# A transformer layer with modulation: the first stage on TensorE and in another order, part of the value products moved into the attention

## The chip, the cores and the metric

The kernel runs on all eight cores of one Trainium2 chip. Each core computes one batch entry of 2048 rows by 1024 features; the cores exchange nothing. The metric is the device time of the slowest core in microseconds (us). Each engine of a core (TensorE or PE, VectorE or DVE, ScalarE or ACT, GpSimd or POOL, SyncE or SP) works through its own list of instructions in order and waits on semaphores that other engines or DMAs raise.

## The reference

For one batch entry x (2048 x 1024), c (1024) and wmod (1024 x 6144):

```
sa, ca, ga, sb, cb, gb = split(silu(c) @ wmod)          # six rows of 1024
h  = layernorm(x) * (1 + ca) + sa
h2 = layernorm(h) * ln_gamma + ln_beta                  # 16 heads of 64
attn = softmax(q k^T / 8) v @ Wo      with q, k, v = h2 @ Wq, Wk, Wv
x  = x + gate(ga) * attn
h  = layernorm(x) * (1 + cb) + sb
x  = x + gate(gb) * (int8-quantised h @ ternary weights)
```

## The kernel before, in words

The first stage forms the shift sa and the scale 1 + ca. SP loads the first 2048 columns of wmod as eight chunks of 1 MB into three buffers (L212), DVE multiplies each chunk by silu(c) and adds it to acc (L462, L466), and TensorE sums acc over the partitions with a matrix of ones (L740). SP then loads the first eight of the 16 tiles of x (128 rows each, 512 KB); tile i + 8 is loaded once tile i has left its buffer (L221).

The second stage is a loop over eight pairs of tiles. DVE takes statistics (L474 to L477), subtracts the mean and multiplies by 1 + ca (L496), multiplies by the root and adds sa with a running sum (L512, here called the shift pass). ACT squares (L378) and writes the second normalisation as bfloat16 (yr, L370); a DMA transposes it into x2T (L218). For each block b of four tiles DVE multiplies x2T by the gain (L530), TensorE multiplies the block by Wk and Wq of the first pair of heads (L761) and by Wv (L750: 32 value units in all, a unit being one tile by 512 columns of Wv, eight products of 512 columns), ACT copies the value units out (L387), DVE copies keys and queries and squares them (L540 to L548), TensorE sums the squares (L774) and DVE takes their maximum (L519, L522), from which a guard for the exponential is made.

The attention is a list of 64 half heads, called heads here. Each has eight steps. A step is a score product (L798, L799, two row groups side by side), one exponential of 128 x 1024 on ACT (L410), and two products with the values (L808). Beside them TensorE computes in each head one unit of keys or queries for the next pair of heads (`fill`, L826, eight products of 512 columns into bank 7) and one sum of squares (L836). In four heads of every eight ACT also computes a guard (three small activations, L395 to L399). In heads 8 to 39 DVE adds one chunk of another part of wmod (`mod_sum`, L590, L594); nine `spread` products in heads 16, 17, 18, 24, 25, 32, 33, 40, 41 (L848, L852) sum these over the partitions through bank 7, and DVE copies them out, for the gates with three more passes. In heads 42 to 49 DVE unpacks the ternary weights (L675, L678). POOL issues the loads of Wq and Wk (L289), of wmod (L309) and of the packed weights (L319). The last stage (output product, second normalisation, quantised product) is not touched.

Of the kernel before, what the change touches and what calls it, by code (L numbers as in the profile page):

```python
# [24 lines left out]
def build_nc():  # L25
# [25 lines left out]
    xt = sb("xt", [128, 8, D], F32, 32)  # L51
# [4 lines left out]
    wst = sb("wst", [128, 3, 2 * D], F32, 88)  # L56
# [14 lines left out]
    acc = sb("acc", [128, 2 * D], F32, 160)  # L71
# [7 lines left out]
    sq = sb("sq", [128, 512], BF16, 206.5)  # L79
# [31 lines left out]
    bst = small("bst", [128, 2, 2, 6], F32)  # L111
    mv1 = small("mv1", [128, 2, 2, 2], F32)
    lv1 = small("lv1", [128, 2, 2], F32)
    r1 = small("r1", [128, 2, 2], F32)
# [23 lines left out]
    assert cur[0] <= 206.5 * KB, cur[0] / KB  # L138
# [9 lines left out]
    d_w = [sem(f"d_w{i}") for i in range(3)]  # L148
    d_x = [sem(f"d_x{i}") for i in range(8)]
# [12 lines left out]
    s_e, s_const, s_one, s_acc, s_mod = sem("e"), sem("const"), sem("one"), sem("acc"), sem("mod")  # L162
    s_ca, s_sa = sem("ca"), sem("sa")
# [29 lines left out]
    def norms_before(u):  # L193
# [4 lines left out]
    PART = {1: 5, 2: 2, 3: 4, 4: 3}  # L198

    SPREAD = {16: (1, 0, 0), 17: (2, 0, 1), 18: (3, 0, 2), 24: (4, 1, 0), 25: (5, 1, 1),  # L200
              32: (6, 0, 0), 33: (7, 0, 1), 40: (8, 1, 0), 41: (9, 1, 1)}

    with nc.Block() as blk:

        @blk.sync
        def _(sy):
            sy.dma_start(cT[:, :], c_h.rearrange("o (k p) -> p (o k)", p=128),
                         allow_slow_non_contiguous=True).then_inc(d_c, 16)
            for i in range(8):
                if i >= 3:  # L210
# [3 lines left out]
            for i in range(8):  # L214
                sy.dma_start(xt[:, i, :], x_h[i * 128:(i + 1) * 128, :]).then_inc(d_x[i], 16)
            for i in range(NT):
                sy.wait_ge(s_y, i + 1)
                sy.dma_start_transpose(x2T[:, :, i * 128:(i + 1) * 128], yr[:, i % 3, :]  # L218
                                       ).then_inc(d_t[i % 3], 16)
                if i < 8:  # L220
                    sy.dma_start(xt[:, i, :], x_h[(i + 8) * 128:(i + 9) * 128, :]  # L221
                                 ).then_inc(d_x[i], 16)
# [57 lines left out]
        def _(g):  # L280
# [6 lines left out]
            def load_qk(p):  # L287
                for w, wh in enumerate((wq_h, wk_h)):
# [4 lines left out]
            g.wait_ge(d_x[0], 16)  # L293
# [6 lines left out]
            g.memset(vt0[:, :, :, 64:128], 1.0)  # L300
            g.wait_ge(s_acc, 8)
# [11 lines left out]
            g.wait_ge(s_vp, 32)  # L313
            g.dma_start(gbias[:, :], fb_h.partition_broadcast(128)).then_inc(d_fb, 16)
            for p in range(6):
                if p == 4:
# [3 lines left out]
                if 1 <= p < 5:  # L320
                    for kc in range(4):
                        mod_load(PART[p], kc, 8 * (p - 1) + kc)

                g.wait_ge(s_fp, 8 * p + 2)
                load_qk(p + 2)
                if 1 <= p < 5:
                    for kc in range(4, 8):
                        mod_load(PART[p], kc, 8 * (p - 1) + kc)

# [13 lines left out]
        def _(a):  # L343
# [4 lines left out]
            a.wait_ge(s_mod, 1)  # L348
            a.activation(ca1[:, :], bank2(2), AF.Identity, bias=onec[:, 0:1]).then_inc(s_ca, 1)
            for it in range(12):  # L350
                if it < 8:
                    g = it
                    a.wait_ge(s_v1, g + 1)
                    a.activation(lv1[:, g % 2, :], mv1[:, g % 2, :, 1], AF.Ln, bias=epsc[:, 0:1])
                    a.drain()
                    a.activation(r1[:, g % 2, :], lv1[:, g % 2, :], AF.Exp, scale=-0.5
                                 ).then_inc(s_r1, 1)
                if 1 <= it < 9:
                    g = it - 1
                    a.wait_ge(s_v2, g + 1)  # L360
                    a.activation(lv2[:, 2 * g:2 * g + 2], va2[:, 2 * g:2 * g + 2], AF.Ln,
                                 bias=epsc[:, 0:1])
                    a.drain()
                    a.activation(r2[:, 2 * g:2 * g + 2], lv2[:, 2 * g:2 * g + 2], AF.Exp,
                                 scale=-0.5).then_inc(s_r2, 1)
                    a.wait_ge(s_n2, g + 1)
                    for i in (2 * g, 2 * g + 1):
                        if i >= 3:
                            a.wait_ge(d_t[i % 3], 16 * (i // 3))
                        a.activation(yr[:, i % 3, :], xt[:, i % 8, :], AF.Identity,  # L370
                                     bias=nm2[:, i:i + 1], scale=r2[:, i:i + 1]).then_inc(s_y, 1)
                if it < 8:
                    g = it
                    for i in (2 * g, 2 * g + 1):
# [3 lines left out]
                        a.activation(jka[:, i % 2, :], xt[:, i % 8, :], AF.Square,  # L378
                                     accum_out=ssq[:, i:i + 1]).then_inc(s_hq, 1)
                if it >= 5 and it % 2 == 1:  # L380
                    b = (it - 5) // 2
                    if b == 0:
                        a.wait_ge(s_one, 1)
                    for n in range(8 * b, 8 * b + (8 if b < 3 else 4)):
                        vt, i = (vt0, vt1)[n // 4 % 2], 4 * b + n % 4
                        a.wait_ge(s_vp, n + 1)
                        a.activation(  # L387
                            vt[:, i, :, :].rearrange("p a (t c) -> p a t c", c=64)[:, :, 0:3:2, :],
                            PS[:, 2 + n % 4, :].rearrange("p (a t c) -> p a t c", t=2, c=64),
                            AF.Copy).then_inc(s_ve, 1)  # L390
# [54 lines left out]
        def _(v):  # L445
# [13 lines left out]
            for i in range(8):  # L459
                v.wait_ge(d_w[i % 3], 16 * (i // 3 + 1))  # L460
                if i == 0:
                    v.tensor_scalar(acc[:, :], wst[:, 0, :], sc[:, 0:1], None, ALU.mult  # L462
                                    ).then_inc(s_acc, 1)
                else:
                    v.wait_ge(s_acc, i)
                    v.scalar_tensor_tensor(acc[:, :], wst[:, i % 3, :], sc[:, i:i + 1], acc[:, :],  # L466
                                           ALU.mult, ALU.add).then_inc(s_acc, 1)
            for it in range(12):
                if it < 8:
                    g = it  # L470
                    for i in (2 * g, 2 * g + 1):
                        v.wait_ge(d_x[i % 8], 16 * (i // 8 + 1))
                        for c in range(2):
                            v.bn_stats(bst[:, i % 2, c, :], xt[:, i % 8, c * 512:(c + 1) * 512])  # L474
# [487 lines left out]
```

## Time and profile before

| | |
|---|---|
| median of 3 runs | 879.36 us (878.16 to 880.79) |
| the profiled execution | 878.58 us |
| its span, slowest core | 877.0 us (cores 869.5 to 877.0) |
| busy share PE, DVE, ACT, POOL | 82%, 70%, 76%, 10% |
| granted TensorE clock, mean | 0.955 to 0.962 of full speed |

The span runs from the first to the last instruction of the core; the 1.6 us beside it are launch and end. A timeline row gives the start, the length, the engine, the line, what is written and read, the shape and the count of merged instructions; in brackets stands how long the engine sat idle before it and what ended the idle time. PEld is the weight load of TensorE. The attention lies between about 164 and 727 us of the span.

### The profile page before, as it was taken

The page shows a single profiled execution, that of the slowest core. Times are in us where ns is not written, and L with a number is a line of the kernel's source. Part 1 is how long each engine was busy: PE and PEld are TensorE (multiplying, and loading weights), DVE is VectorE, ACT ScalarE, POOL GpSimd, SP SyncE. Part 2 cuts the span into 40 slices and gives each one's busy share as a digit, 9 for nine tenths or more (in the row PEclk, how much of TensorE's full clock was granted, in tenths as well). Part 3 has the DMA queues.
Part 4 walks back from the last instruction along what each step waited for, and adds up shares of the span by engine and source line. Part 5 has one row for each costly group of instructions (what it writes and reads, how often), then busy time and mean ns, then how long its engine had stood idle before and what let it go on. Part 6 is the DMA issues. An engine that isn't in the chain of part 4 may idle for free.

```text
span 877.0 us, 12077 instructions; the slowest of 8 cores (869.5 to 877.0 us)
## 1 busy us (share of the span) xinstructions
PE 716.5 (82%) x3366; PEld 247.5 (28%) x3432; DVE 611.4 (70%) x911; ACT 667.3 (76%) x815; POOL 86.9 (10%) x86
## 2 busy tenths in 40 slices
PE   0204669999999989998989999999998777879877
PEld 0001224323222323322322322332332223334332
DVE  3599872246577788787767776787565656788885
ACT  0046464599999998999998999999999993555452
POOL 1220000010010010001011000000000001322331
PEclk9965789999999999999999999999999899989999
DMA  7997352040042234224235212212002241345434
GB/s 230 312 183 197 85 73 46 31 84 10 13 87 79 64 83 84 81 68 79 85 108 106 58 37 37 46 34 56 10 16 93 66 142 42 91 149 176 151 90 167
DMA packets 84096, 79.96 MB, mean 91 GB/s; under 512 B 63168, under 2 KB 71360, under 8 KB 83008
## 3 DMA queue, kind: packets, MB, share of 16 engines
q1 hardware_dynamic: 59024, 50.35, 20.9%
q0 software_dynamic: 25008, 28.85, 15.1%
q8 instruction: 29, 0.48, 0.2%
q14 instruction: 35, 0.29, 0.1%
HBM read 60.31 MB, written 8.39 MB: 78 GB/s over the span
## 4 chain that ended last, share of the span: by engine, by line
PE 59%; DVE 16%; issue 9%; ACT 9%; DMA 5%; DVEq 1%; ACTq 1%; SPq 0%; POOL 0%; POOLq 0%
PE PS L808 22%; PE PS L798 15%; PE PS L826 11%; PE PS L750 5%; ACT pr L410 5%; DMA wst<-wmod 4%; PE PS L836 2%; DVE x L697 2%; DVE hr L727 2%; DVE hr L730 2%; ACT jkb L425 2%; PE PS L924 2%; DVE bst L474 1%; DVE acc L466 1%; PE PS L740 1%
## 5 line engine op out<-in xcount | busy, mean ns | idle before, releaser
L410 ACT ACTIVATE pr<-PS,negB 128x1024 bf16<-128x1024 f32 x512 | 524.4, 1122 | 18.1 <-PE PS L799 17.2
L808 PE MATMUL PS<-pr,vt 128*128 128x512 bf16 x987 | 249.2, 384 | 6.0 <-issue 5.8
L808 PEld LDWEIGHTS PS<-pr,vt 128*128 128x128 bf16 x1024 | 85.9, 98 | 160.6 <-issue 86.2
L826 PE MATMUL PS<-x2T,wqk 128*128 128x512 bf16 x452 | 126.1, 379 | 4.4 <-issue 2.0
L571 DVE COPY ot<-PS 64x512 f32<-64x512 f32 x64 | 44.1, 689 | 103.2 <-PE PS L808 102.4
L578 DVE RECIPROCAL rt<-rt 128x256 f32<-128x256 f32 x64 | 111.6, 1745 | 0.3
L798 PE MATMUL PS<-q_st,k_st 64*128 64x512 bf16 x256 | 76.5, 379 | 17.7 <-ACT pr L410 16.2
L798 PE MATMUL PS<-q_sw,k_sw 64*128 64x512 bf16 x256 | 78.0, 385 | 8.4 <-ACT pr L410 8.3
L799 PE MATMUL PS<-q_st,k_st 64*128 64x512 bf16 x256 | 78.3, 386 | 0.0
L799 PE MATMUL PS<-q_sw,k_sw 64*128 64x512 bf16 x256 | 77.1, 381 | 0.0
L924 PE MATMUL PS<-wtf,qT 128*128 128x512 bf16 x251 | 61.0, 397 | 17.1 <-DVE x L704 16.9
L750 PE MATMUL PS<-wv,x2T 128*128 128x512 bf16 x252 | 61.3, 403 | 14.6 <-ACT vt L387 14.2
L908 PE MATMUL PS<-wop,attn 128*128 128x512 bf16 x251 | 58.9, 386 | 8.8 <-DVE x L697 8.5
L425 ACT ACTIVATE jkb<-x 128x1024 bf16<-128x1024 f32 x16 | 16.9, 1057 | 55.5 <-DVE x L697 55.5
L826 PEld LDWEIGHTS PS<-x2T,wqk 128*128 128x128 bf16 x464 | 40.1, 97 | 62.0 <-issue 27.9
L339 POOL TENSOR_TENSOR x<-x,gbias 128x1024 f32<-128x1024 f32 x16 | 37.7, 2354 | 122.0 <-DVE hr L730 122.0
L309 POOL DMA_DIRECT2D wst<-wmod x32 | 17.8, 557 | 278.2 <-DVE macc L594 195.9
L572 DVE COPY rt<-PS 64x512 f32<-64x512 f32 x64 | 44.1, 689 | 0.9
L761 PE MATMUL PS<-x2T,wqk 128*128 128x512 bf16 x46 | 13.8, 455 | 33.6 <-DVE x2T L530 33.5
L924 PEld LDWEIGHTS PS<-wtf,qT 128*128 128x128 bf16 x256 | 25.2, 101 | 52.4 <-issue 26.9
L750 PEld LDWEIGHTS PS<-wv,x2T 128*128 128x128 bf16 x256 | 26.1, 103 | 48.9 <-issue 22.4
L740 PE MATMUL PS<-acc,onesf 128*128 128x512 f32 x8 | 5.8, 892 | 38.9 <-DVE acc L466 38.9
(117 smaller groups left out, 740.9 us busy)
## 6 DMA issues: line engine op xcount, KB each, us to landing
wst<-wmod POOLq DMA_DIRECT2D x32, 512.0 KB, 4.1
wst<-wmod SPq DMA_DIRECT2D x8, 1024.0 KB, 8.7
xt<-x SPq DMA_DIRECT2D x16, 512.0 KB, 8.5
xr<-x SPq DMA_DIRECT2D x16, 512.0 KB, 3.3
out<-x SPq DMA_DIRECT2D x16, 512.0 KB, 3.2
q_sw<-q_st SPq DMA_DIRECT2D x64, 64.0 KB, 2.0
wos<-wo POOLq DMA_DIRECT2D x8, 512.0 KB, 4.7
wqk<-wq POOLq DMA_DIRECT2D x8, 256.0 KB, 6.4
```

Of the source, the lines that this page charges most:

```text
L339: g.tensor_tensor(x1[:, k % 7, :], x1[:, k % 7, :], gbias[:, :], ALU.add).then_inc(s_xg, 1)
L410: a.activation(pr[:, s % 7, :], bank2(2 * (s % 3)), AF.Exp, bias=negB[:, 4 * (p % 2) + qb:4 * (p % 2) + qb + 1], scale=0.125).then_inc(s_e ...
L571: v.tensor_copy(ot[val, o, :], PS[val, 6, :])
L572: v.tensor_copy(rt[val, o, :], PS[den, 6, :]).then_inc(s_o, 1)
L578: v.reciprocal(rt[:, n % 2, c], rt[:, n % 2, c])
L750: ins = t.matmul(PS[:, bank, :], x2T[:, k, i * 128:(i + 1) * 128], wvh[:, k, :], start=(k == 0), stop=(k == FC - 1))
L798: t.matmul(PS[:, b, :], ke, qe, start=True, stop=True)
L799: t.matmul(PS[:, b + 1, :], ko, qo, start=True, stop=True, tile_position=(64, 0)).then_inc(s_qk, 1)
L808: ins = t.matmul(PS[:, 6, :], vt[:, j + 8 * h, p % 4, m], pr[:, s % 7, c], start=(j == 0 and h == 0), stop=(j == 7 and h == 1))
L826: ins = t.matmul(PS[:, 7, :], wqk[:, up % 2, w, k, :], x2T[:, k, ub * 512:(ub + 1) * 512], start=(k == 0), stop=(k == 7))
L908: ins = t.matmul(PS[:, 2 * (k % 2) + c, :], attn[:, d, k * 128:(k + 1) * 128], wop[:, d, c * 512:(c + 1) * 512], start=(d == 0), stop=(d = ...
L924: ins = t.matmul(PS[:, 4 + 2 * (i % 2) + c, :], qT[:, i % 4, f, :], wtf[:, f, c * 512:(c + 1) * 512], start=(f == 0), stop=(f == FC - 1))
```

## The change: what it does

- The modulation rows of the first stage are made by TensorE. DVE writes scb, silu(c) spread over 128 columns (eight small scalings). wmod comes in 16 chunks of 512 KB into four buffers, first the eight of the scale, then the eight of the shift, and each chunk takes two float32 products of 512 columns. A chunk is loaded when TensorE is done with the chunk four before it.
- SP loads the scale's chunks, then eight tiles of x, then the shift's chunks, then the other eight tiles. All 16 tiles have buffers of their own. POOL's loads of the first Wq, Wk and the first half of Wv wait for chunk 6 (before: for tile 0), that of the second half of Wv for chunk 14.
- DVE does statistics and the scale pass for four pairs as soon as 1 + ca is there, and for pair i + 4 inside turn i of the loop. The copies and squares of keys and queries go from DVE to ACT. The gain of the last block is done in two halves.
- Ahead of the attention 24 value units are computed, four of them around the first score products. The other eight (second half of Wv, tiles 8 to 15) are computed in heads 0 to 15, one tile by 256 columns in each, eight products through bank 7; DVE copies them out, and the next `fill` waits for the copy.
- `mod_sum` moves to heads 18 to 33, 36 to 43 and 48 to 55, `spread` to heads 32 to 36, 44, 45, 56 and 57.

The core of the diff:

```diff
-            for i in range(8):
-                if i >= 3:
-                    sy.wait_ge(s_acc, i - 2)
-                sy.dma_start(wst[:, i % 3, :], wm_h[i * 128:(i + 1) * 128, 0:2 * D]
-                             ).then_inc(d_w[i % 3], 16)
+            for n in range(16):
+                if n == 8:
+                    for i in range(8):
+                        load_x(i)
+                if n >= 4:
+                    sy.wait_ge(s_acc, n - 3)
+                c = slice(D, 2 * D) if n < 8 else slice(0, D)
+                sy.dma_start(wst[n % 4][:, :], wm_h[n % 8 * 128:(n % 8 + 1) * 128, c]
+                             ).then_inc(d_w[n % 4], 16)
+            for i in range(8, NT):
+                load_x(i)
...
+            g.wait_ge(s_acc, 6)
             load_qk(0)
...
+            g.wait_ge(s_acc, 14)
             g.dma_start(wv2[:, :, :], wv_h[:, 512:1024].rearrange("(k r) c -> r k c", r=128)
...
+            t.wait_ge(s_scb, 1)
+            for n in range(16):
+                t.wait_ge(d_w[n % 4], 16 * (n // 4 + 1))
+                for c in range(2):
+                    ins = t.matmul(PS[:, 2 * (n // 8) + c, :], scb[:, n % 8, :],
+                                   wst[n % 4][:, c * 512:(c + 1) * 512],
+                                   start=(n % 8 == 0), stop=(n % 8 == 7))
+                ins.then_inc(s_acc, 1)
...
+            v.wait_ge(s_ca, 1)
+            for g in range(4):
+                stats(g)
+                scale(g)
+            v.wait_ge(d_gb, 32)
+            v.wait_ge(s_sa, 1)
+            for it in range(10):
...
+                if it in (2, 4, 6):
+                    b = (it - 2) // 2
+                    gain(b, slice(b * 512, b * 512 + 512), True)
+                if it == 7:
+                    gain(3, slice(1536, 1792), False)
+                if it == 8:
+                    gain(3, slice(1792, 2048), True)
...
+            def values(h, ks):
+                if h >= 16:
+                    return
+                i, c = 8 + h % 8, slice(256 * (h // 8), 256 * (h // 8) + 256)
+                for k in ks:
+                    if k == 0:
+                        t.wait_ge(s_fe, h + 1)
+                    ins = t.matmul(PS[:, 7, 0:256], x2T[:, k, i * 128:(i + 1) * 128], wv2[:, k, c],
+                                   start=(k == 0), stop=(k == 7))
...
-    SPREAD = {16: (1, 0, 0), 17: (2, 0, 1), 18: (3, 0, 2), 24: (4, 1, 0), 25: (5, 1, 1),
-              32: (6, 0, 0), 33: (7, 0, 1), 40: (8, 1, 0), 41: (9, 1, 1)}
+    PART = ((5, 18, 0), (2, 26, 1), (4, 36, 0), (3, 48, 0))
+    SPREAD = {32: (1, 0, 0), 33: (2, 0, 1), 34: (3, 0, 2), 35: (4, 1, 0), 36: (5, 1, 1),
+              44: (6, 0, 0), 45: (7, 0, 1), 56: (8, 0, 0), 57: (9, 0, 1)}
```

## Rows read from the trace of the kernel before

**Rows 1.** The page, chain that ended last, share of the span by engine.

```profile
PE 59%; DVE 16%; issue 9%; ACT 9%; DMA 5%; DVEq 1%; ACTq 1%; SPq 0%; POOL 0%; POOLq 0%
```

**Rows 2.** Timeline of the first stage, from silu(c) to the first shift pass.

```profile
5.33 0.17 DVE L457 TENSOR_TENSOR sc<-cT,ce 128x8 f32<-128x8 f32 x1
...
38.94 5.82 PE L740 MATMUL PS<-acc,onesf 128*128 128x512 f32 x8 [38.94 <-DVE acc L466]
...
43.31 0.19 PEld L740 LDWEIGHTS PS<-acc,onesf 128*128 128x128 f32 x1 [0.49 <-issue]
43.74 0.19 PEld L740 LDWEIGHTS PS<-acc,onesf 128*128 128x128 f32 x1 [0.24 <-issue]
44.85 1.11 ACT L349 ACTIVATE ca<-PS,onec 128x1024 f32<-128x1024 f32 x1 [40.16 <-PE PS L740]
...
48.54 1.28 DVE L512 SCALAR_TENSOR_TENSOR xt<-xt,r,sa 128x1024 f32<-128x1024 f32 x1
```

**Rows 3.** DMA queues (packets, MB, share) of 30 to 38 us.

```profile
q1 hardware_dynamic: 569, 2.59, 98.5%
```

**Rows 4.** DMA queues of 38 to 50 us: SP's, then POOL's.

```profile
q1 hardware_dynamic: 742, 2.67, 66.5%
q0 software_dynamic: 2099, 0.61, 49.9%
```

**Rows 5.** DMA queue of POOL's loads, 50 to 62 us.

```profile
q0 software_dynamic: 1889, 1.85, 108.9%
```

**Rows 6.** Timeline of one turn of the second stage and of block 0.

```profile
56.89 2.37 ACT L370 ACTIVATE yr<-xt,nm,r 128x1024 bf16<-128x1024 f32 x2 [1.94 <-DVE nm L502]
...
59.12 2.47 DVE L474 BATCH_NORM_STATS2 bst<-xt 128x6 f32<-128x512 f32 x4
...
62.40 2.48 DVE L496 SCALAR_TENSOR_TENSOR xt<-xt,mv,ca 128x1024 f32<-128x1024 f32 x2
...
64.86 1.28 DVE L512 SCALAR_TENSOR_TENSOR xt<-xt,r,sa 128x1024 f32<-128x1024 f32 x1
...
67.28 2.47 DVE L474 BATCH_NORM_STATS2 bst<-xt 128x6 f32<-128x512 f32 x4
...
75.44 2.67 DVE L530 TENSOR_SCALAR x2T<-x2T,gcol,bcol 128x512 bf16<-128x512 bf16 x8
...
78.25 6.55 PE L761 MATMUL PS<-x2T,wqk 128*128 128x512 bf16 x16 [33.50 <-DVE x2T L530]
...
84.64 7.07 PE L750 MATMUL PS<-wv,x2T 128*128 128x512 bf16 x31
```

**Rows 7.** Windows: stretch, PE, PEld, DVE, ACT, POOL busy (count), granted clock, DMA share, GB/s.

```profile
124.00:128.00 4.00, 1.27 (x4) 0.47 (x5) 3.92 (x12) 4.00 (x9) 0.00 (x0) 0.65 0.77 133
```

**Rows 8.** Timeline: a maximum of block 2, and the first unbroken row of exponentials.

```profile
145.35 0.69 DVE L519 TENSOR_REDUCE nk<-PS 128x1 f32<-128x512 f32 x1 [5.90 <-PE PS L774]
...
169.88 19.27 ACT L410 ACTIVATE pr<-PS,negB 128x1024 bf16<-128x1024 f32 x19 [3.86 <-PE PS L799]
```

**Rows 9.** Timeline of TensorE in the attention: the sum of squares, one per head.

```profile
180.49 0.38 PE L836 MATMUL PS<-sq,onesb 128*128 128x512 bf16 x1
...
188.66 0.38 PE L836 MATMUL PS<-sq,onesb 128*128 128x512 bf16 x1
...
299.14 0.38 PE L836 MATMUL PS<-sq,onesb 128*128 128x512 bf16 x1
...
308.02 0.38 PE L836 MATMUL PS<-sq,onesb 128*128 128x512 bf16 x1
...
338.20 0.38 PE L836 MATMUL PS<-sq,onesb 128*128 128x512 bf16 x1
```

**Rows 10.** Waits of 170 to 330 us: in total, times, longest.

```profile
PE PS L798 <- ACT pr L410: 4.5, 9, 0.8
```

**Rows 11.** Timeline of ACT after a guard in head 17.

```profile
318.30 5.13 ACT L410 ACTIVATE pr<-PS,negB 128x1024 bf16<-128x1024 f32 x5
```

**Rows 12.** Timeline of DVE in head 32, its first sum of a new part.

```profile
459.02 0.75 DVE L590 TENSOR_SCALAR macc<-wst,sc 128x1024 f32<-128x1024 f32 x1 [3.47 <-DMA wst<-wmod]
```

More of the change, by code:

```diff
@@ L70, in build_nc @@
     pr = sb("pr", [128, 7, 1024], BF16, 160)
-    acc = sb("acc", [128, 2 * D], F32, 160)
+    scb = sb("scb", [128, FC, 128], F32, 160)
+    wst = [sb(f"wst{i}", [128, D], F32, (136, 140, 152, 156)[i]) for i in range(4)]
     ot = sb("ot", [128, 2, 512], F32, 174)
@@ L319, in _ @@
                         g.dma_start(pk[:, b, :], pk_h[b * 128:(b + 1) * 128, :]).then_inc(d_pk, 16)
[L320 to L328, printed above, removed]
+                if h + 2 in PARTW:
+                    n, kc, _ = PARTW[h + 2]
+                    mod_load(PART[n][0], kc, 8 * n + kc)
+                if h % 8 == 3 and h < 48:
+                    g.wait_ge(s_fp, h - 1)
+                    load_qk(h // 8 + 2)
             g.wait_ge(s_fe, 58)
@@ new lines, in _ @@
+                if it + 4 < 8:
+                    root1(it + 4)
+                if it < 8:
+                    c = slice(2 * it, 2 * it + 2)
+                    a.wait_ge(s_v2, it + 1)
+                    a.activation(lv2[:, c], va2[:, c], AF.Ln, bias=epsc[:, 0:1])
+                    a.drain()
+                    a.activation(r2[:, c], lv2[:, c], AF.Exp, scale=-0.5).then_inc(s_r2, 1)
+                    a.wait_ge(s_n2, it + 1)
+                    for i in (2 * it, 2 * it + 1):
+                        if i >= 3:
+                            a.wait_ge(d_t[i % 3], 16 * (i // 3))
+                        a.activation(yr[:, i % 3, :], xt[i][:, :], AF.Identity,
+                                     bias=nm2[:, i:i + 1], scale=r2[:, i:i + 1]).then_inc(s_y, 1)
@@ L458, in _ @@
             v.drain()
[L459 to L467, printed above, removed]
@@ new lines, in _, with stats, scale @@
+            ins.then_inc(s_scb, 1)
+            def stats(g):
+                for i in (2 * g, 2 * g + 1):
+                    v.wait_ge(d_x[i], 16)
+                    for c in range(2):
+                        v.bn_stats(bst[:, i % 4, c, :], xt[i][:, c * 512:(c + 1) * 512])
+                v.drain()
+                v.bn_aggr(mv1[:, 2 * g, :], bst[:, 2 * g % 4, :, :])
+                v.bn_aggr(mv1[:, 2 * g + 1, :], bst[:, 2 * g % 4 + 1, :, :]).then_inc(s_v1, 1)
+            def scale(g):
+                v.wait_ge(s_v1, g + 1)
+                for i in (2 * g, 2 * g + 1):
+                    v.scalar_tensor_tensor(xt[i][:, :], xt[i][:, :], mv1[:, i, 0:1], ca1[:, :],
+                                           ALU.subtract, ALU.mult).then_inc(s_t, 1)
@@ new lines, in gain @@
+            def gain(b, c, last):
+                for i in range(c.start // 128, c.stop // 128):
+                    v.wait_ge(d_t[i % 3], 16 * (i // 3 + 1))
+                for k in range(FC):
+                    ins = v.tensor_scalar(x2T[:, k, c], x2T[:, k, c], gcol[:, k:k + 1],
+                                          bcol[:, k:k + 1], ALU.mult, ALU.add)
+                if last:
+                    ins.then_inc(s_x2, 1)
+            v.wait_ge(s_ca, 1)
+            for g in range(4):
+                stats(g)
+                scale(g)
@@ L584, in normalise, with mod_sum @@
                                 rt[:, n % 2, :], ALU.mult).then_inc(s_at, 1)
-            def mod_sum(kc, n):
-                macc = (macc0, macc1)[n // 8 % 2]
+            def mod_sum(kc, n, j):
+                macc = (macc0, macc1)[j]
                 v.wait_ge(d_m[n % 2], 16 * (n // 2 + 1))
@@ L745, in _, with value_unit @@
             t.wait_ge(d_qk[0], 32)
-            def value_unit(n, bank):
-                i, wvh = 4 * (n // 8) + n % 4, (wv, wv2)[n // 4 % 2]
+            def value_unit(i, half, bank):
+                wvh = (wv, wv2)[half]
                 for k in range(FC):
```

298 lines of the change are left out of this document (131 added, 167 removed).

## The prediction

> **What bounds the kernel now.** I read the shares of the chain first: TensorE carries 59%, DVE 16%, ACT 9%, DMA 5% [rows 1]. One figure for the whole span hides stages with different limits, so I then read each stage in the timeline. Up to 49 us the limit is DMA and the first modulation sum: no pass over x that needs the shift can start before 48.54 [rows 2]. The second stage alternates between DVE, which has 8.16 us of work a turn (67.28 - 59.12, [rows 6]), and TensorE, behind whose value units DVE's maxima wait: 5.90 us in block 2 [rows 8]. It ends where the exponentials run without a break; the third starts at 169.88 and 19 fill 19.27 us [rows 8], 1.01 each, so the fifth starts at 171.9. In the attention TensorE and ACT are nearly even. A head without a guard takes 188.66 - 180.49 = 8.17 us, one with a guard 308.02 - 299.14 = 8.88 [rows 9]. ACT alone would need 8 x (5.13 - 1.11)/4 = 8.04 us for eight exponentials (five in 5.13 us, the last one 1.11 long, [rows 11]), so TensorE sets the first kind and ACT, with its guard, the second. TensorE waits for ACT only 4.5 us in 160 [rows 10].
>
> The change moves work over this border, so I count two things: how much earlier the fifth exponential starts, and how much longer the heads get.
>
> **Part 1, the first stage.** The old sum on TensorE, four float32 products of 512 columns, is eight records in 5.82 us. The first five take 43.31 - 38.94 = 4.37, 0.87 each, the later ones 0.43 (43.74 - 43.31, [rows 2]). That is the ratio of a half clock to a full one, though the granted clock in those windows reads full speed. A chunk is two products, four records: 3.4 us at first, 1.7 once warm. silu(c) is ready at 5.5 and eight small DVE passes (0.17 the one before them, [rows 2]) end near 7. Then TensorE does chunk 0 until 10.4 and the others at 1.7 to 2.7; four buffers hold the loads back at first, as a 512 KB load needs some 3.5 us from issue (an estimate, 512 KB at the rate below being 1.6 and the rest latency). The scale's last chunk is done at about 23, the row 1 + ca is out 1.11 later [rows 2], at 24. DVE then does four pairs, (62.40 - 59.12) + 2.48, less 0.1 of overlap, some 5.5 each with waits, until about 46, unless x comes later.
>
> The shift waits for DMA. Behind the scale 4.2 MB of x and 4.2 MB of shift must land, with POOL's 1.57 MB (as written) beside them, since those loads now start near 20 instead of 38. Alone SP's queue moved 2.59 MB in 8 us, 324 GB/s [rows 3]. Beside POOL's queue it moved 2.67 MB in 12 us, 222 GB/s, and POOL's 0.61 MB [rows 4]. From 20 to 22 us at 324, then at 222: x is in at 37 and the shift, of which the first chunk finds TensorE cold, at about 56. With the last chunk's 1.7 and a copy of 1.1 (as 1 + ca) the shift row is ready at **59.5**, and the first shift pass starts **11 us later** than now. Bounds: POOL's loads alone filled the engines with 1.85 MB in 12 us (108.9%, [rows 5]), so as engine time they are 10.2 us and all of it would fit by 55; if all eight shift chunks ran cold behind x, 39 + 8 x 3.4 + 1.1 gives 67.
>
> **Part 2, the second stage.** After that four pairs are half done. Turns 0 to 2 are 8.16 each, then the gain of block 0 (2.67, [rows 6]): its x2T is ready at 59.5 + 24.5 + 2.7 = 86.7 (now 78.1). What follows I step by block, in which DVE's maxima still stand behind value units:
> - Block 0: keys and queries on a cold TensorE 6.55, four value units 7.07 (31 of 32 records), sums and maxima (0.69 each, [rows 8]) 1.9: DVE free at +15.5. Then a shift pair 2.5, squares, root and nm about 2.5, gain 2.67: block 1 ready at +23.1, 109.8.
> - Block 1: warm, 3.5 + 7.1 + 1.7, then 7.5 as before: 129.6. The four value units of the second half hide in the 7.5. Statistics and scale passes are used up, so turns 4 to 7 cost DVE half of the old ones; this is where the stage gains.
> - Block 2: 1.75 + 7.1 + 0.9, then the two half gains and the last transposes (yr 2.37 for a pair, [rows 6], and about 4 to land): 143.
> - Block 3: TensorE has been idle for over 4 us. The stretch 124 to 128, where it did 1.27 us of work, shows what comes of that: a granted clock of 0.65 on average [rows 7], between its two levels. I take keys at the half clock, 3.4, one value unit in part so, 2.6, then sum of squares, a unit, two score products, guards, a unit, and the exponentials: 14.
>
> The fifth exponential starts at 157 instead of 171.9: **-15 us**. Of this 8 units x 8 products x 0.22 = 14 us is TensorE work that only moved. Bounds -8 (shift at 67) to -20 (shift at 55, a warm block 3). ACT's new copies and squares (about 0.6 each) lie where it waited for value units.
>
> **Part 3, heads 0 to 15.** Each gets eight products of 256 columns. At the full clock one of 512 repeats at 7.07/32 = 0.22 [rows 6]; the new ones at 0.11 if the weight load hides as it does there: 0.87 a head. They follow three value products, while the copy out of bank 7 that they wait for ends about 1 us before, and DVE's own copy (some 0.4) has 1.5 us until the next `fill`: neither wait costs. A head without guard goes from 8.17 to about 9.1; one with guard from 8.88 to 9.3, as ACT's guard takes the same time away that TensorE now fills. The mean goes from (308.02 - 180.49)/15 = 8.50 [rows 9] to 9.2: 16 x 0.7 = **+11 us**. Bounds: ACT sets all and only 9.03 - 8.50 is paid, +8.5; each small product takes as long as one of 512, +22. I take near the lower end, since the load of 128 columns was hidden in every row of this kind.
>
> On this a rule of the Trainium skill speaks against the change. "TensorE: Matmul & The Clock Gate", section "Back-to-back issue gap", gives a sustained 81 ns for loads and products of 128 columns against 56 for a product by itself; an estimate by it, 25 ns more for each of 16 x 8 products, adds 3 us. The same passage gives 131 ns for 512 columns, and the row here has 220, so the measurement decides on its figures, and I keep the term.
>
> **Part 4, the other parts of the modulation.** From 308.02 to 338.20 three heads with `spread` and `mod_sum` took 30.2 us against 8.17 + 2 x 8.88 = 25.9 [rows 9]: +4.3, or 1.4 for each; the nine come to 13. In the new order only heads 32, 33 and 36 have both, 44 and 45 meet the unpacking, 56 and 57 nothing; and in head 32 a stall of 3.47 us on a late load [rows 12] goes, since POOL now issues each load two heads ahead. I take **-2.5**; bounds -5 and +2, as five spreads in a row let DVE fall behind, and the unpacking (1.4 us) joins a `mod_sum` in four heads.
>
> **The sum.** 878.6 - 15 + 11 - 2.5 = 872.1 against the profiled execution; the median lies 0.8 above that, so **873 us**.
>
> **The rivals.**
> 1. *No change: the shift is late.* All shift chunks cold, or x and POOL's loads in the way: first shift pass at 67, lead 7.5 instead of 15. For it: TensorE idles some 15 us before them, and DMA is full [rows 4]. Against: chunks land every 2.3 us and keep it busy, and the clock came back within 4.4 us in the old sum. 873 + 7.5 = 880. Chance 0.17.
> 2. *Slower: the small products are not small.* In bank 7, in heads 0 to 15, each of the 256-column products takes the 0.22 of a full one, by load or by waits: 1.73 - 0.4 a head, +22. It decides from 17.5/16 = 1.1 us a head on. For it: TensorE has no slack [rows 10]; against: the hidden loads. 884. Chance 0.13.
> 3. *More gain: the front reaches its lower bound* (shift at 55, block 3 warm) and the heads pay 8.5: 865. Chance 0.13.
> 4. *The spreads cost more in a row* (+2 instead of -2.5), which makes 878. For it: DVE has over 9 us of work in heads 32, 33. Chance 0.08.
>
> The forecast has 0.49, with 868 to 877. A change within 0.3% (876.7 to 882.0) can't be told from none by this measurement. Faster: 0.47 + 0.13 + 0.03 = 0.63; same: 0.02 + 0.15 + 0.05 = 0.22; slower: the rest, 0.15. Range 862 to 885.
>
> **What would show it.** The products on scb end at about 23 and 58 us. Shift pass 0 starts near 59.5, the first products on x2T near 87; fifth exponential near 157. Sums of squares 9.1 apart in heads 0 to 15 without a guard; no DMA wait ahead of macc. I am wrong if the shift pass starts after 65, if heads take over 9.6, or if the heads from 32 on lose more than 14 us.

## The result, and the profile after

The changed kernel takes 884.32 us (median of 7 runs, 883.14 to 886.55), the kernel before beside it 879.98 (878.16 to 881.15): ratio 1.0052 [1.0038, 1.0067]. It is **slower by 0.5%**, where 0.7% faster was forecast. The number lies inside the range, the sign is wrong. In some executions the cores of one die showed a lower granted clock; these are left out of every ratio, and as only one execution of e5 below was free of that, e5 has a trace and no ratio.

The page of after: the span, the chain by engine, the group of products on wmod with its idle time, and two rows of the section on DMA issues (bytes of each, us from issue to landing).

```profile
span 883.4 us, 12360 instructions; the slowest of 8 cores (877.3 to 883.4 us)
PE 63%; DVE 16%; ACT 8%; issue 7%; DMA 4%; DVEq 1%; SPq 1%; ACTq 0%
L762 PE MATMUL PS<-wst,scb 128*128 128x512 f32 x64 | 36.2, 720 | 33.6 <-DMA wst<-wmod 23.4
wst<-wmod SPq DMA_DIRECT2D x16, 512.0 KB, 10.9
xt<-x SPq DMA_DIRECT2D x16, 512.0 KB, 15.5
```

Against [rows 1] TensorE's share of the chain went from 59% to 63%. The products on wmod take 36.2 us, and TensorE stood idle 33.6 us before them, mostly for wmod. A load landed 10.9 us after issue on the median of all 16 chunks; 3.5 stood in the prediction's sum for the first stage. For the scale's eight chunks alone the shortest, median and longest time to landing are:

```profile
DMA to landing us min/median/max: 3.9/7.3/11.2
```

The timelines of the first stage on core 0 of after, TensorE, then ACT and DVE; [rows 2] is its counterpart.

```profile
10.14 11.14 PE L762 MATMUL PS<-wst,scb 128*128 128x512 f32 x20 [10.14 <-DVE scb L489]
22.12 1.96 PE L762 MATMUL PS<-wst,scb 128*128 128x512 f32 x4 [0.83 <-DMA wst<-wmod]
...
45.13 9.00 PE L762 MATMUL PS<-wst,scb 128*128 128x512 f32 x16 [15.52 <-DMA wst<-wmod]
58.30 2.88 PE L762 MATMUL PS<-wst,scb 128*128 128x512 f32 x4 [4.17 <-DMA wst<-wmod]
62.44 7.32 PE L762 MATMUL PS<-wst,scb 128*128 128x512 f32 x12 [1.26 <-DMA wst<-wmod]
69.86 1.02 ACT L380 ACTIVATE sa<-PS 128x1024 f32<-128x1024 f32 x1 [19.41 <-PE PS L762]
71.12 1.28 DVE L528 SCALAR_TENSOR_TENSOR xt<-xt,r,sa 128x1024 f32<-128x1024 f32 x1 [18.75 <-ACT sa L380]
```

The first shift pass starts at 71.12, where 59.5 was forecast and 48.54 stood before [rows 2]. DVE had been idle for 18.75 us. Before the products of the shift stands a wait for DMA each time, 15.52 us ahead of the first ones.

The windows of core 0 of after (columns as in [rows 7]):

```profile
10.00:15.00 5.00, 4.86 (x6) 2.19 (x7) 0.00 (x0) 0.00 (x0) 0.00 (x0) 1.00 0.48 167
15.00:20.00 5.00, 5.00 (x13) 2.26 (x12) 0.00 (x0) 0.00 (x0) 0.00 (x0) 1.00 0.70 174
```

TensorE is busy all the time here, but the DMA engines are only 48% and 70% busy, at 167 and 174 GB/s; on core 4 of the kernel before they moved 249 and 339 in these two stretches. SP issues four chunks between 1.58 and 3.9 us and the fifth only at 13.98, when TensorE is done with the first. TensorE waits for DMA later, for what was not loaded here.

The gains of blocks 0 to 3 and the exponentials on core 0 of after (DVE, then ACT), and two of TensorE's rows on keys and queries:

```profile
94.90 2.66 DVE L512 TENSOR_SCALAR x2T<-x2T,gcol,bcol 128x512 bf16<-128x512 bf16 x8
118.02 2.67 DVE L512 TENSOR_SCALAR x2T<-x2T,gcol,bcol 128x512 bf16<-128x512 bf16 x8 [0.15 <-issue]
139.89 2.67 DVE L512 TENSOR_SCALAR x2T<-x2T,gcol,bcol 128x512 bf16<-128x512 bf16 x8 [0.15 <-issue]
152.54 4.18 DVE L512 TENSOR_SCALAR x2T<-x2T,gcol,bcol 128x256 bf16<-128x256 bf16 x16
171.50 6.30 ACT L439 ACTIVATE pr<-PS,negB 128x1024 bf16<-128x1024 f32 x6 [0.64 <-PE PS L827]
...
120.95 5.13 PE L785 MATMUL PS<-x2T,wqk 128*128 128x512 bf16 x16 [2.50 <-DVE x2T L512]
156.97 3.57 PE L785 MATMUL PS<-x2T,wqk 128*128 128x512 bf16 x8 [5.15 <-DVE x2T L512]
```

The blocks are ready 23.1, 21.9 and 14.2 us apart (forecast 23.1, 19.8, 13.4), and the fifth exponential follows 14.8 behind (14). It starts at 171.5 here. I compare means over the eight cores of one execution, read from each core's timeline:

| | first shift pass | first product of block 0 | fifth exponential | ratio |
|---|---|---|---|---|
| before | 46.7 | 77.2 | 170.2 | 1 |
| after | 69.6 | 96.3 | 167.7 | 1.0052 |

So the front gave 2.5 us instead of 15. The heads took what they were expected to. TensorE's sums of squares on core 0 of after, as in [rows 9]:

```profile
180.83 0.38 PE L866 MATMUL PS<-sq,onesb 128*128 128x512 bf16 x1
189.87 0.38 PE L866 MATMUL PS<-sq,onesb 128*128 128x512 bf16 x1
199.21 0.38 PE L866 MATMUL PS<-sq,onesb 128*128 128x512 bf16 x1
...
317.61 0.38 PE L866 MATMUL PS<-sq,onesb 128*128 128x512 bf16 x1
...
686.37 0.38 PE L866 MATMUL PS<-sq,onesb 128*128 128x512 bf16 x1 [0.91 <-DVE rt L583]
```

A head without guard takes 9.04, one with guard 9.34; 15 heads take 317.61 - 180.83 = 136.8 us, 9.12 each against 8.50. The first to the last row are 505.5 us apart, in the kernel before on the same core 497.0: the heads cost 8.5 us in all. Together: -2.5 + 8.5 = +6.0, and +4.3 was measured. The mean span of the eight cores in the two profiled executions rose by 5.6 us, from 873.9 to 879.5; the metric takes the slowest core.

### The profile page after: what moved, and what is told of

It is laid out like the page before. It is cut to its first block, busy times and chain, and to the rows that moved or that the text cites. A ratio compares the mean times of both kernels' runs of the same rounds, so it can differ in the third digit from the quotient of the medians.

```text
span 883.4 us, 12360 instructions; the slowest of 8 cores (877.3 to 883.4 us)
## 1 busy us (share of the span) xinstructions
PE 742.7 (84%) x3483; PEld 264.3 (30%) x3552; DVE 599.0 (68%) x914; ACT 673.2 (76%) x820; POOL 88.3 (10%) x86
## 4 chain that ended last, share of the span: by engine, by line
PE 63%; DVE 16%; ACT 8%; issue 7%; DMA 4%; DVEq 1%; SPq 1%; ACTq 0%
PE PS L836 23%; PE PS L826 15%; PE PS L856 11%; ACT pr L439 4%; DMA wst<-wmod 3%; PE PS L774 3%; PE PS L762 3%; PE PS L866 2%; DVE hr L746 2%; DVE hr L749 2%; DVE x L716 2%; ACT jkb L454 2%; PE PS L785 2%; PE PS L877 2%; DVE x2T L512 1%
## 5 line engine op out<-in xcount | busy, mean ns | idle before, releaser
L856 PE MATMUL PS<-x2T,wqk 128*128 128x512 bf16 x448 | 125.6, 380 | 2.6 <-issue 1.7
L826 PE MATMUL PS<-q_st,k_st 64*128 64x512 bf16 x256 | 76.8, 379 | 14.8 <-ACT pr L439 13.7
L827 PE MATMUL PS<-q_sw,k_sw 64*128 64x512 bf16 x256 | 77.2, 381 | 0.0
L762 PE MATMUL PS<-wst,scb 128*128 128x512 f32 x64 | 36.2, 720 | 33.6 <-DMA wst<-wmod 23.4
L856 PEld LDWEIGHTS PS<-x2T,wqk 128*128 128x128 bf16 x464 | 40.2, 97 | 59.8 <-issue 25.5
L785 PE MATMUL PS<-x2T,wqk 128*128 128x512 bf16 x47 | 16.7, 528 | 38.5 <-DVE x2T L512 38.5
L774 PE MATMUL PS<-wv,x2T 128*128 128x512 bf16 x187 | 43.1, 383 | 0.3
L954 PEld LDWEIGHTS PS<-wop,attn 128*128 128x128 bf16 x256 | 25.0, 99 | 41.4 <-issue 13.3
## 6 DMA issues: line engine op xcount, KB each, us to landing
wst<-wmod SPq DMA_DIRECT2D x16, 512.0 KB, 10.9
```

The source lines that it names most:

```text
L762: ins = t.matmul(PS[:, 2 * (n // 8) + c, :], scb[:, n % 8, :], wst[n % 4][:, c * 512:(c + 1) * 512], start=(n % 8 == 0), stop=(n % 8 == 7))
L774: ins = t.matmul(PS[:, bank, :], x2T[:, k, i * 128:(i + 1) * 128], wvh[:, k, :], start=(k == 0), stop=(k == FC - 1))
L826: t.matmul(PS[:, b, :], ke, qe, start=True, stop=True)
L827: t.matmul(PS[:, b + 1, :], ko, qo, start=True, stop=True, tile_position=(64, 0)).then_inc(s_qk, 1)
L856: ins = t.matmul(PS[:, 7, :], wqk[:, up % 2, w, k, :], x2T[:, k, ub * 512:(ub + 1) * 512], start=(k == 0), stop=(k == 7))
L954: ins = t.matmul(PS[:, 2 * (k % 2) + c, :], attn[:, d, k * 128:(k + 1) * 128], wop[:, d, c * 512:(c + 1) * 512], start=(d == 0), stop=(d = ...
```

## The experiments

Each is told by its edit, on the changed kernel if nothing else is said. The forecast's sum has two open sides: why the shift is late, and whether the heads or the rest hold something too.

**POOL's loads out of the way.** Their first load waits for the last chunk instead of chunk 6.

```diff
-            g.wait_ge(s_acc, 6)
+            g.wait_ge(s_acc, 16)
...
-            g.wait_ge(s_acc, 14)
```

> The changed kernel with one edit: POOL's loads of the first Wq, Wk and both halves of Wv all wait until TensorE has done the last shift chunk (16) instead of 6 and 14. Theory A (POOL's loads take the DMA engines from x and the shift; in the changed kernel SP's queue moved only 1.48 MB in 11 us at 45 to 56 us): the shift row is ready near 58 instead of 69.9, the first shift pass starts some 11 us earlier, and as block 0 still needs 27 us after it the late loads are hidden: 872 to 876 us. Theory B (SP's own order and the four buffers set the time, POOL's share doesn't matter): first shift pass within 2 us of 71, time 884 or, if Wv now comes too late, up to 890. Theory C (the late start of TensorE's products, 10.1 instead of 7, is what is carried through): as B.

Measured: ratio 1.0097 [1.0079, 1.0114], slower still. The first shift pass moved from 69.6 to 63.8 on the mean, so POOL's loads cost the shift 6 us; the shift row near 58 and 872 to 876 us that were expected did not come. But block 0 moved from 96.3 to 98.3. The rows of ACT, DVE and POOL on core 3 say why:

```profile
88.11 1.24 ACT L410 ACTIVATE yr<-xt,nm,r 128x1024 bf16<-128x1024 f32 x1 [6.26 <-DMA x2T<-yr]
96.35 6.00 DVE L511 TENSOR_SCALAR x2T<-x2T,gcol,bcol 128x512 bf16<-128x512 bf16 x8 [1.90 <-DMA x2T<-yr]
97.09 3.51 POOL L308 MEMSET vt<- 128x4096 bf16 x1 [29.79 <-ACT yr L410]
```

ACT waited 6.26 us for a transpose into x2T, which now ran beside POOL's loads, and the gain took 6.00 us instead of 2.67, because POOL's memset fell upon it. A move of a load is no removal: it met the next transfer.

**The memset at the start.** POOL's memset of vt0 goes behind the wait for s_y 6 (e2); e3 has this and the edit of e1.

> The changed kernel with one edit: POOL's fill of vt0 with ones, which starts at 4.1 us and beside which DVE's pass on 8 columns took 3.29 us instead of 0.17, moves behind tile 5 of the second stage. Theory C (the late start is carried through to the shift): TensorE's first product starts at 7 instead of 10.1, the scale row comes 3 us earlier and the shift row too, 881 us. Theory A (DMA sets the shift): the scale row comes 1 to 3 us earlier, the shift row less than 1.5 us, 883 to 884.

> Both edits together. Theory A with C on top: the shift row near 55, first shift pass near 56, 869 to 873 us, and so faster than the kernel before by 0.7 to 1.2 per cent. Theory B: 882 to 884.

Measured: e2 1.0052 [1.0032, 1.0072], as without the edit; e3 1.0103 [1.0065, 1.0142]. In after DVE's first pass had taken 3.29 us on 8 columns where 0.17 is usual, beside that memset. With the memset gone the first product came at 7.4 to 10.3 us on the eight cores, 8.8 on the mean instead of 10.2, now behind DMA: two of its rows, on core 6 and core 1.

```profile
7.37 5.39 PE L762 MATMUL PS<-wst,scb 128*128 128x512 f32 x8 [7.37 <-DMA wst<-wmod]
10.32 4.61 PE L762 MATMUL PS<-wst,scb 128*128 128x512 f32 x5 [10.32 <-DMA wst<-wmod]
```

The first shift pass moved from 69.6 to 68.3 on the mean (and from 63.8 in e1 to 61.6 in e3), so the stall cost the shift some 1 to 2 us; the time does not show it. In e3 two memsets in a row stretched the gain of core 3 to 9.21 us.

**The heads.** No small value products at all in heads 0 to 15: the second half of Wv for tiles 8 to 15 isn't computed, POOL fills its place with ones.

```diff
-                if h >= 16:
-                    return
+                return
```

> The changed kernel without the value products in heads 0 to 15, their copies and the waits for them: the second half of Wv is not applied to tiles 8 to 15, POOL fills that part with ones instead. If the third term of the prediction was sized right, heads without guard take 8.16 instead of 9.03, those with guard 8.88 instead of 9.3, in all 10 us less: 874. If the waits of these products cost more than their columns, over 12 us less. The first shift pass stays at 69 to 71.

Measured: 876.99 us, ratio 0.9972 [0.996, 0.9984]: 7 us less than after, where 10 were expected. Heads without guard went back to 8.16 us, and the first 15 heads took 127.5 us instead of 136.6 (core 1), 9.1 less. The five heads with `spread` in a row gave some of it back: two of them took 11.16 and 11.54 us instead of 10.81 and 9.95. So the small products cost at most what their own time is, and rival 2 (22 us) is out, though its total, 884, is the one that was measured.

The old order of `mod_sum` and `spread` instead of the new one:

> The changed kernel with mod_sum and spread in the heads of the kernel before (8 to 39; 16, 17, 18, 24, 25, 32, 33, 40, 41), the rest unchanged. If the fourth term (-2.5, of which -1.7 is seen between the traces) is right, 2 us slower than the changed kernel, 886. If the new places cost as much as the old ones: the same, 884. In heads 8 to 15 the sums now meet the small value products on DVE; if that matters, over 888.

Measured: 1.0059 [1.0039, 1.0078] against 1.0052, some 0.6 us and not clear of the intervals. Its traces do not show a gain by the new order inside the heads: the first to the last sum of squares are 504.6 us apart in e7 and 505.5 in after (core 1: 504.3 and 505.4). What follows the last one took 198.2 us in e7 and 197.0 in after on the mean. The 2 us that were expected did not come.

**More buffers for wmod.** Twelve instead of four (the other eight lie where x2T is written later), and SP waits only from the thirteenth chunk on.

```diff
-                if n >= 4:
-                    sy.wait_ge(s_acc, n - 3)
+                if n >= 12:
+                    sy.wait_ge(s_acc, n - 11)
```

> The changed kernel with twelve buffers for the chunks of wmod instead of four (the other eight lie where x2T is written later), so that SP issues up to 12 chunks without waiting for TensorE. POOL's loads as in the changed kernel. Theory B2 (the wait of each chunk for the one four before it leaves the DMA engines idle: 167 and 174 GB/s at 10 to 20 us where the kernel before moved 249 and 339): over 290 GB/s from 5 us on, the scale row near 24 instead of 29.7, the first shift pass near 55 to 60 instead of 71, the fifth exponential 11 to 15 us earlier, 869 to 874 us. Theory A2 (the late shift comes from POOL's loads beside it, of which the first run took away 7 us): scale row earlier, but first shift pass still after 65, 880 to 884.

The windows of core 2, to be read against those of after:

```profile
10.00:15.00 5.00, 4.85 (x7) 2.12 (x8) 0.00 (x0) 0.00 (x0) 0.00 (x0) 1.00 0.96 327
15.00:20.00 5.00, 4.10 (x11) 1.60 (x9) 0.00 (x0) 0.00 (x0) 0.00 (x0) 1.00 1.00 274
20.00:30.00 10.00, 7.06 (x16) 2.88 (x16) 1.56 (x3) 1.11 (x1) 2.65 (x3) 1.00 1.02 327
```

The DMA engines are full from 10 us on, and the first shift pass starts at 59.8 on the mean, 9.8 us earlier. That is the forecast's 59.5 only by its number: the forecast counts from 48.54, the slowest core of before, and the mean of before is 46.7, so the pass comes 13.1 us later than before where 11 were forecast. The fifth exponential starts at 164.2, 3.5 us earlier than in after, where 11 to 15 were expected. The next kernel, e6, is e5 with the memset behind POOL's first loads:

> As the twelve buffers, and POOL's fill of vt0 moves from 4 us to behind its first loads. If DVE's pass on 8 columns was held by that fill, it takes 0.17 instead of 3.29 and TensorE's first product starts 2 to 3 us earlier. Theory B2 with DMA as the only limit behind it: the shift row moves by less than 1 us, time within 1 us of the run with twelve buffers alone. If TensorE's chunks were the limit: 2 to 3 us faster.

Measured: 1.0009 [0.9989, 1.0029]; shift pass 58.9, block 0 at 91.4, fifth exponential 163.3. The late shift is thus put right, and the kernel only equals the one before. Between shift pass and block 0 there are 32.5 us where 27.2 were forecast.

Two others on this base: all sixteen chunks ahead of x (e8, on e5), and POOL's loads behind the last chunk (e12, on e6).

> As the twelve buffers, but SP loads the scale's chunks, then the shift's, then all of x. The shift row comes near 35 to 40. DVE does the first four pairs only as x lands (4.2 MB, 32 to 48 us), so that the first shift pass starts near 55 to 58. If order of x and shift matters little once DMA is full: within 3 us of the run with twelve buffers. If x before the shift is what hides the four pairs on DVE: 5 us or more slower than it.

> Twelve buffers, the late fill, and POOL's loads only after the last shift chunk. Theory D (the stage up to block 0 is bound by the sum of all bytes that have to land, so what is taken from the shift is paid by the transposes and the other eight tiles): first shift pass at 52 to 56 instead of 60.6, but block 0 of x2T no earlier than 92, time 882 to 888. Rival A: block 0 comes as much earlier as the shift pass, 5 to 8 us, and the time is 873 to 876.

Measured: e8 1.0021 [0.9993, 1.0048], shift pass 64.6 where 55 to 58 were expected; but block 0 at 92.0 all the same. TensorE was done with the shift at 43.3, but on core 0 x let DVE begin its statistics only at 42.88, and sa's copy, at 62.55, stands in ACT's list behind the roots of the first four pairs. e12 0.9998 [0.9985, 1.0011], shift pass 55.7, block 0 at 89.6, which is between its two theories: block 0 keeps 1.8 us of 3.2, and the time does not move. In all four block 0 starts between 89.6 and 92.1, whether the shift pass comes at 55.7 or at 64.6. So something beside the shift sets it.

**What set block 0.** In e6 the rows of ACT and DVE on core 2:

```profile
83.37 1.24 ACT L411 ACTIVATE yr<-xt,nm,r 128x1024 bf16<-128x1024 f32 x1 [5.46 <-DMA x2T<-yr]
86.79 0.16 DVE L536 SCALAR_TENSOR_TENSOR mm<-sh 128x2 f32<-128x2 f32 x1 [5.08 <-ACT jka L387]
```

DMA queues and issues of 66 to 80 us there (POOL's queue, SP's queue; the transposes' median time to landing):

```profile
q0 software_dynamic: 1432, 1.44, 68.0%
q1 hardware_dynamic: 1300, 1.34, 46.7%
x2T<-yr SPq DMA_TRANSPOSE x3, 12.2
```

The transposes land 12.2 us after issue; three buffers of yr hold ACT back by them, and ACT holds DVE. Full here is the DMA, with POOL's queue as the larger share. About 1 MB of its 1.44 is the second half of Wv (issued at chunk 14), the rest still the first half, as the same stretch of e13 below shows with 0.48 MB. Moving that load behind the sixth written tile is the test, on e6 (e13), on e12 (e16) and in the changed kernel itself (e15):

```diff
-            g.wait_ge(s_acc, 14)
+            g.wait_ge(s_y, 6)
             g.dma_start(wv2[:, :, :], wv_h[:, 512:1024].rearrange("(k r) c -> r k c", r=128)
                         ).then_inc(d_v[1], 16)
```

> Twelve buffers, the first memset behind POOL's first loads (as in e6_buffers_memset), and POOL's load of the second half of Wv issued only when block 0's six first tiles are written (s_y 6) instead of at chunk 14. Theory T (block 0's transposes land late because that 1 MB load, 28 us long in that run, shares the DMA engines with the last eight tiles of x): the first shift pass stays near 59 (57 to 59 on the mean over cores), the transposes land in under 8 us instead of 12.2, block 0's products start at 59 + 27.2 = 86 to 88 instead of 91.4, the fifth exponential at 158 to 160 instead of 163.3, and the kernel takes 875 us (ratio 0.996). Rival X (the last eight tiles of x alone fill the engines): block 0 stays above 90, the ratio at 1.000. Rival L (the load is missed later): block 1's value units wait for it and the fifth exponential is no earlier than 163.

> The changed kernel itself, four buffers, with only that load moved. With four buffers the last tiles of x and the load meet block 0 less (block 0 took 26.7 us from the shift pass there, as forecast). Theory T: the shift pass 1 to 2 us earlier, at 68, the rest follows: ratio 1.003 to 1.004. Rival X: 1.005 as the changed kernel.

> e12_pool_late_buffers (POOL's first loads only behind the last chunk, shift pass at 55.7, block 0 at 89.6) with the second half of Wv moved behind the sixth written tile too. Theory T: the transposes no longer share with 1 MB of it, block 0 at 85 to 87, fifth exponential 157 to 159, ratio 0.996. Rival X: block 0 at 89 or later, ratio 1.000.

The issues and queues of e13 on core 3, 66 to 80 us, SP's queue first:

```profile
q1 hardware_dynamic: 3069, 1.61, 69.9%
q0 software_dynamic: 487, 0.48, 20.7%
...
x2T<-yr SPq DMA_TRANSPOSE x4, 4.5
```

The timeline of e13 on core 3, DVE, then ACT:

```profile
60.64 1.28 DVE L527 SCALAR_TENSOR_TENSOR xt<-xt,r,sa 128x1024 f32<-128x1024 f32 x1 [10.43 <-ACT sa L379]
84.41 2.67 DVE L511 TENSOR_SCALAR x2T<-x2T,gcol,bcol 128x512 bf16<-128x512 bf16 x8
...
159.27 6.30 ACT L438 ACTIVATE pr<-PS,negB 128x1024 bf16<-128x1024 f32 x6 [0.64 <-PE PS L826]
```

Measured: e13 **876.27 us, ratio 0.9962** [0.995, 0.9973]. The transposes of this stretch land after 4.5 to 5.0 us on the eight cores, where e6 has 11.5 to 13.9. Shift pass 59.8, block 0 at 86.4 and fifth exponential at 158.3 on the mean: as theory T had it, but for a shift pass 0.8 us later than its bound and 876.3 us instead of 875. The load was not missed later: on core 3 it landed at about 98 us, and TensorE's first products with it start at 100.24, without a wait. e16: 0.9934 [0.9914, 0.9953], at 56.3, 85.1 and 156.6. e15, four buffers: 1.0053 [1.0035, 1.0071], 69.7 and 96.4, unchanged, where theory T had 1.003 to 1.004. There the shift comes so late that most of the load is over before the transposes begin: on core 0 of after it is issued near 67 us and landed by 88, the first transpose goes out at 80.5, and the first two land after 7.3 us, those behind them after 3.1. So moving the load is worth nothing with four buffers, and twelve buffers without it brought the fifth exponential from 167.7 to 163.3 (e6), where both brought it to 158.3.

The Trainium skill, "DMA: Bandwidth & Descriptors", section "Queues, rings and completion order", says that each DMA engine takes turns between the queues that have work, a whole packet at a time; a transpose behind a full queue of another engine would then be held up by every turn. The trace agrees in direction: 12.2 us against 4.5 with that load gone. It does not show the turns.

**Value units and the clock.** Four whole value units (second half, tiles 8 to 11) return to block 2, and only heads 0 to 7 have small products: e9 on e6, e14 on e13, e17 on e16; e18 is e14 again, beside e17. e10 (on e6) and e11 (on e9) add float32 products without use ahead of block 0, e10 also four in block 2.

```diff
-                if it == 7:
-                    for n in range(16, 20):
+                if it in (7, 8):
+                    for n in range(4 * (it - 3), 4 * (it - 3) + 4):
...
-                if h >= 16:
+                if h >= 8:
                     return
```

> The run with twelve buffers and the late fill, with eight of the sixteen small value products taken back: the second half of Wv for tiles 8 to 11 is computed as four full value units in block 2 of the second stage (as in the kernel before), heads 0 to 7 do tiles 12 to 15. TensorE idles 5.5 us there and then runs at the half clock. If so, the four units (6.9 us) cost the fifth exponential no more than 0 to 2 us, heads 8 to 15 fall from 9.03 and 9.3 to 8.16 and 8.9, 5 us in all, and the kernel takes 875 to 878, 0.3 to 0.6 per cent faster than the kernel before. If the units delay the attention by their whole length, the time stays at 881 to 883.

> The run with twelve buffers and the late fill, with products that nobody reads: six float32 products of 512 columns ahead of block 0, once tile 4 has had its shift pass, and four in the idle time of block 2. Theory: the half clock at blocks 0, 1 and 3 costs 3, 1.6 and 2.5 us on the path, so the fifth exponential comes 4 to 7 us earlier and the time is 876 to 879. Rival: those waits are hidden behind DVE and ACT, less than 1.5 us.

> The value units taken back and the six products ahead of block 0. If the two add up: 871 to 875, some 0.7 to 1 per cent faster than the kernel before. If block 0's clock is hidden: as the units alone, 875 to 878.

> The same move of that load on the kernel with four units back in block 2 (e9_units_back, ratio 0.9955). Theory T: block 0 at 87, fifth exponential at 159 to 160, 871 us, ratio 0.991 to 0.992. Rival X: as e9, 0.995 to 0.996.

> e16_all_late (ratio 0.9934) with four value units back in block 2 (the edit of e9_units_back, which was worth 0.5 to 0.6% on e6 and on e13). If the two add up, as they did on e13: shift pass 56, block 0 at 85, fifth exponential 156 to 157, ratio 0.987 to 0.989, 868 to 870 us. Rival: TensorE is what limits blocks 2 and 3 once block 0 is early, so the units cost what the heads save and the ratio stays at 0.990 or above, as e14_units_back_second_half_late.

> e14_units_back_second_half_late once more beside e17 on the same chip, so that the two are compared with the same runs of the kernel before: 0.990. If the 1.2 us of earlier block 0 in e16 is real, e17 comes out 1 to 2 us faster than this.

| | ratio | shift pass | block 0 | fifth |
|---|---|---|---|---|
| e9 | 0.9955 [0.9939, 0.997] | 59.9 | 92.1 | 163.3 |
| e10 | 0.9997 [0.998, 1.0013] | 59.6 | 91.5 | 160.7 |
| e11 | 0.9959 [0.9946, 0.9971] | 59.8 | 92.3 | 163.2 |
| e14 | 0.990 [0.9865, 0.9935] | 59.5 | 86.2 | 157.5 |
| e17 | 0.9884 [0.9864, 0.9904] | 56.3 | 85.9 | 157.6 |
| e18 | 0.9882 [0.9865, 0.9898] | 59.5 | 86.2 | 157.0 |

The four units in block 2 don't delay the fifth exponential (163.3 in e6 and e9; 158.3 in e13, 157.5 in e14): TensorE had that time free. They take the heads' sum on core 0 from 505.5 to 500.7 us. The idle products of e10 bring the fifth exponential 2.6 us forward (4 to 7 were expected), but its ratio isn't clear of e6's, and with e9 the six ahead of block 0 bring nothing; whether a warm clock ahead of block 0 is worth something stays open. e17 lies in the range that was expected of it, but adds nothing to e14 run beside it (e18): of the shift pass 3.2 us earlier block 0 keeps 0.3 us and the fifth exponential none. Its rival saw the limit in blocks 2 and 3; the trace shows the gain lost ahead of block 0. In e16, where POOL's first loads wait for the last chunk as well, the first transposes on core 3 land after 9.9 and 9.6 us: those loads now lie beside them. **869.35 us (e18, ratio 0.9882) and 869.13 (e17) beat both kernels by over 1%.**

## Why the prediction was wrong, by its own steps

- **Part 1, the step that failed.** The shift row was put at 59.5 with the shift pass beside it, measured 69.86 and 71.12 (69.6 on the mean). The mis-sized term is the loading through four buffers: 3.5 us from issue to landing were assumed and the DMA engines taken as full from 20 us on; measured were 3.9 to 11.2 us for the scale's chunks, median 7.3, and 9.2 to 22.0 for the shift's, which share the engines with x and POOL's loads. The first four land between 8 and 14 us, and until TensorE frees a buffer nothing more is issued: the engines were 48% and 70% busy at 10 to 20 us. Twelve buffers (e5) started the scale row's copy 2.1 us earlier on the mean (26.8), the shift's first product 4.0 (40.6), and ended its last one 9.8 earlier (58.4). The rate beside POOL's queue, 222 GB/s, was about right: on core 0 of e13 SP's queue moved 4.93 MB between 45 and 66 us, 235 GB/s. The scale row, forecast for 24, came at 30.8 (the copy of 1.11 us began at 29.71; on the mean it was out at 30.1). Only 2.1 us of that are the buffers, by e5; about 3 are the first product, at 10.14 instead of 7, of which e2 gives 1.4 to the memset and the rest to the first chunk's landing. A warm chunk took 1.96 us, not 1.71. One bound does not come out of its own terms: x and the shift at 324 GB/s, 25.9 us, and POOL's 10.2 end at 56, not 55, and with the last chunk and the copy the shift row is at 59, hardly below the forecast itself.
- **Part 2, right in its increments with the changed kernel's late shift.** From the shift pass to block 0's x2T 97.56 - 71.12 = 26.4 (27.2), then 23.1, 21.9, 14.2 and 14.8 (23.1, 19.8, 13.4 and 14). The one that is off, 2.1 us in block 1, has keys and queries at 5.13 us instead of 3.5, after 2.50 us without work on TensorE, in a stretch (120 to 125 us) whose granted clock is 0.66. Block 3's half clock was forecast and came (3.57). But this part held only because the shift was late: with it on time a second cost appeared that the sum didn't have (it gave a transpose about 4 us to land), the transposes behind POOL's load, 32.5 us from the shift pass to block 0 in e6 against 26.6 in e13.
- **Part 3, right.** 9.04 and 9.34 us a head (forecast 9.1 and 9.3), 15 x (9.12 - 8.50) = 9.3 us, 10 with the sixteenth (forecast 11). Without the small products (e4) the first 15 heads were 9.1 us shorter, the whole kernel 7.
- **Part 4, not shown.** From the sixteenth sum of squares to the last, after took 368.7 us and before 370.4 (core 3 of after, core 4 of before), 1.7 less where 2.5 were forecast; but the old order in the changed kernel (e7) took 368.0 there, so the new order is not what gained them. The five spreads in a row cost 9.96, 10.81, 9.95, 9.92 and 9.34 us a head on core 0.
- **The sum holds with the measured terms.** Fifth exponential on the mean over cores, plus 8.5 for the heads (3.7 with four units back), against the 879.7 to 880.0 us of before: after -2.5 + 8.5 = +6.0 (measured +4.3); e6 -6.9 + 8.5 = +1.6 (+0.8 by its ratio); e13 -11.9 + 8.5 = -3.4 (-3.4); e14 -12.7 + 3.7 = -9.0 (-9.7, and -8.8 by its ratio). The 3.1 us between e13's -11.9 and the forecast's -15 are 2.1 of shift pass (13.1 later than before instead of 11), -0.6 up to block 0 and 1.6 behind it.
- **The rivals.** What happened is rival 1, the late shift, beyond its own bound (71.12 on core 0, bound 67); it had 0.17 and an 880. Its reason was only partly right: the eight shift chunks took 9.00 + 2.88 + 7.32 = 19.2 us, 3.5 more than eight warm ones and far from the 27 of eight cold ones; POOL's loads cost 6 us (e1), and the forecast had them in its rate; what it lacked were loads that wait for buffers. Rival 2's time, 884, was met by another mechanism, so that number is met by luck, and so is the range. Rival 4 (+2 for the spreads) is not borne out either: old and new order differ by 0.6 us in time (e7). The bound of 67 was worked out by adding chunk times behind an x that lands at 39, with DMA full throughout, and no bound let the loads wait for TensorE.

## What to carry to other kernels

Where a load waits for the buffer that a compute engine frees, count the bytes in flight and the landing time under those loads, not the rate of a stretch with many buffers; a DMA share of 48% in a stretch whose loads TensorE waits for later says that buffers are too few. A load that nobody needs yet belongs behind the small transfers that somebody waits for, and moving it costs nothing only if the place that it moves to is empty. Work moved under the attention costs its full length in the heads where that engine sets the pace (9.04 - 8.17 = 0.87 us) and half of it where another one does (9.34 - 8.88 = 0.46 us, in heads with a guard); leave it in the stage where the engine is idle.

## What the runs showed of the hardware that was not expected

- A DVE tensor-scalar pass stands still while POOL's memset runs: 3.29 us for 8 columns (0.17 otherwise), 6.00 and 9.21 us for the gain (2.67). The Trainium skill, "SBUF — State Buffer", section "SBUF: two separate sides", describes a port pair that DVE, in some of its passes, and GpSimd take for a whole instruction, so that the other waits it out; by that rule the pass may be longer by a memset of 3.5, and the rows agree: 6.00 - 2.67 = 3.3, and with two memsets 9.21 - 2.67 = 6.5.
- A DMA transpose of one tile landed 4.5 us after issue with POOL's load away, 12.2 us beside it.
- A float32 product pair with new weights took 1.96 us warm; the sum of before, with the same weights throughout, gave 1.7 ([rows 2]).
